# Two attention and expert blocks on one core: order of the second batch's maxima, the routing chain and the expert spreads

## The diff under test

The items are dealt out two in each unit instead of eleven in five units, starting one item further on, and the transpose of the last group's maxima is held back to unit 13 of the second batch. On TensorE, ScalarE and VectorE the routing step of a unit is called ahead of that unit's `pv`, items or maxima instead of behind them; most steps get a unit that is one or two earlier. On ScalarE the copy of a finished group stands ahead of the unit's exponential. The three first spreads are called in units 19, 21 and 23 of the second batch; all spreads of the first batch use one bank, and those of the second another. The scaled tokens move to the part of `pair` that held the first batch's keys, with the hidden activations behind them.

```diff
--- before.py
+++ after.py
@@ -72,11 +72,12 @@
 
 T_NORM0, T_NORM1, T_NORM2, T_NORM3, T_TURN, T_PROJ, T_IN, T_GATE, T_PICK, T_COMB, T_NEXT = range(11)
 
-UNIT_PE = {1: (0, T_NORM0), 3: (0, T_NORM1), 4: (0, T_NORM2), 5: (0, T_NORM3), 7: (0, T_TURN), 9: (0, T_PROJ),
-           11: (1, T_NORM0), 13: (0, T_IN), 15: (0, T_GATE), 17: (0, T_COMB), 18: (1, T_NORM1), 21: (1, T_NORM2)}
-UNIT_ACT = {8: (0, T_PROJ), 13: (0, T_IN), 15: (0, T_GATE), 18: (0, T_COMB)}
-UNIT_DVE = {1: (0, T_NORM0), 3: (0, T_NORM1), 4: (0, T_NORM2), 5: (0, T_NORM3), 9: (0, T_PROJ), 11: (1, T_NORM0),
-            12: (0, T_IN), 15: (0, T_GATE), 16: (0, T_PICK), 18: (1, T_NORM1), 21: (1, T_NORM2)}
+UNIT_PE = {0: (0, T_NORM0), 1: (0, T_NORM1), 2: (0, T_NORM2), 5: (0, T_NORM3), 6: (0, T_TURN), 8: (0, T_PROJ),
+           10: (1, T_NORM0), 13: (0, T_IN), 14: (0, T_GATE), 16: (1, T_NORM1), 18: (0, T_COMB), 21: (1, T_NORM2)}
+UNIT_ACT = {6: (0, T_PROJ), 13: (0, T_IN), 15: (0, T_GATE), 18: (0, T_COMB)}
+UNIT_DVE = {0: (0, T_NORM0), 1: (0, T_NORM1), 2: (0, T_NORM2), 5: (0, T_NORM3), 8: (0, T_PROJ), 10: (1, T_NORM0),
+            12: (0, T_IN), 14: (0, T_GATE), 15: (0, T_PICK), 16: (1, T_NORM1), 21: (1, T_NORM2)}
+UNIT_SPREAD = {19: 0, 21: 1, 23: 2}
 
 TAIL_PE = {(0, 1): T_TURN, (0, 3): T_PROJ, (3, 0): T_IN, (3, 2): T_GATE, (5, 2): T_COMB}
 TAIL_ACT = {(0, 1): T_PROJ, (2, 2): T_NEXT, (3, 0): T_IN, (4, 0): T_GATE, (5, 2): T_COMB}
@@ -187,8 +188,8 @@
         NH = 2 * HC
         NEC = 3
         pair = sb("pair", [P, 2 * (NH + NEC), T], F32R)
-        hid_h, hid_l = pair[:, 0:NH], pair[:, NH:2 * NH]
-        ec_h, ec_l = pair[:, 2 * NH:2 * NH + NEC], pair[:, 2 * NH + NEC:]
+        ec_h, ec_l = pair[:, 0:NEC], pair[:, NEC:2 * NEC]
+        hid_h, hid_l = pair[:, 2 * NEC:2 * NEC + NH], pair[:, 2 * NEC + NH:]
         keys = pair[:, 0:12].rearrange("p (b n) t -> p b (n t)", b=NB)
         kz = keys[:, :, 0:H * TKP].rearrange("p b (q g k) -> p b q g k", q=HQ, g=HG)
         kz_t = keys[:, :, H * TKP:H * TKP + HQ * P].rearrange("p b (q g k) -> p b q g k", q=HQ, g=HG)
@@ -404,13 +405,14 @@
             ITEMS += part
         ITEMS.append(("max", NM - 1))
         FIRST = 6
-        ALONE = ITEMS.index(("max", 0)) + 6
-        PER_UNIT = (3, 2, 2, 2, 2)
+        LAST_MAX = UNITS_ALL - HG - 3
+        ALONE = ITEMS.index(("max", 0)) + 7
+        PER_UNIT = (2, 2, 2, 2, 2)
 
         def items_upto(u):
 
             a, i = divmod(u + 1, HG + 1)
-            return min(len(ITEMS), ALONE + a * sum(PER_UNIT) + sum(PER_UNIT[:i]))
+            return min(len(ITEMS) - (u < LAST_MAX), ALONE + a * sum(PER_UNIT) + sum(PER_UNIT[:i]))
 
         def items_after(u):
             return range(items_upto(u - 1) if u >= 0 else 0, items_upto(u))
@@ -430,7 +432,7 @@
             return bank[ITEM_BANK[ITEMS.index((kind, m))]]
 
         def spread_bank(n):
-            return XP[1][1] if n < 2 or n >= E else XP[0][1]
+            return XP[n // E][1]
 
         def pv_done(u):
 
@@ -787,22 +789,21 @@
             for i in range(1, FIRST):
                 item(i)
             for u in range(-1, UNITS_ALL + LAG + 1):
+                m, late = divmod(u - LAG - 1, HG + 1)
+                if late == HG and m >= 0:
+                    group_out(m)
                 if 0 <= u < UNITS_ALL:
                     exps(u)
+                if u - UPB in UNIT_ACT:
+                    tail(*UNIT_ACT[u - UPB])
+                if u - UPB in UNIT_SPREAD:
+                    scaled_hi(UNIT_SPREAD[u - UPB])
                 if u < UNITS_ALL:
                     for i in items_after(u):
                         if i >= FIRST:
                             item(i)
-                m, late = divmod(u - LAG - 1, HG + 1)
-                if late == HG and m >= 0:
-                    group_out(m)
-                if u - UPB in UNIT_ACT:
-                    tail(*UNIT_ACT[u - UPB])
-                if u in (UNITS_ALL, UNITS_ALL + 2):
-                    scaled_hi((u - UNITS_ALL) // 2)
             for c in range(HC):
                 hidden(0, c)
-            scaled_hi(2)
             for n in range(NB * E):
                 for i in range(HC + 1):
                     if (n, i) in TAIL_ACT:
@@ -1016,7 +1017,8 @@
                     pe.wait_ge(o_ev_ready, b * HQ + hq + 1)
                     if b == 1:
 
-                        pe.wait_ge(*((o_f_ready, 1), (gap_ready, 1), (comb_f_ready, 1), (ec_ready, 2))[hq])
+                        if hq < 3:
+                            pe.wait_ge(*((o_f_ready, 1), (gap_ready, 1), (comb_f_ready, 1))[hq])
                     if b == 0 and hq < 2:
                         wait_item(LAST[TB[hq]])
                     if hq >= 2:
@@ -1059,9 +1061,10 @@
                 if e == 0:
                     pe.wait_ge(comb_f_ready, b + 1)
                     pe.wait_ge(pick_ready, 1)
-                pe.wait_ge(*((ec_ready, n) if n else (o_normed, HQ + 2)))
-                if n == 2:
-                    pe.wait_ge(o_ev_ready, NB * HQ)
+                if n:
+                    pe.wait_ge(ec_ready, n)
+                else:
+                    wait_item(LAST[XP[0][1]])
                 pe.matmul(bank[spread_bank(n)][:], pick_e[:, e], comb_f[:, b], start=True, stop=True)\
                   .then_inc(comb_b_mm, 1)
 
@@ -1086,6 +1089,8 @@
                 if e == 0 and c == 0:
 
                     pe.wait_ge(b2_ready, 1)
+                    if b == 0:
+                        pe.wait_ge(o_ev_ready, NB * HQ)
                     for k in range(3):
                         pe.matmul(y, b2_part[:, k], comb_f[:, b], start=k == 0, stop=False)
                 g = n * HC + c
@@ -1107,19 +1112,18 @@
             for u in range(-1, UNITS_ALL + LAG):
                 if 0 <= u < UNITS_ALL:
                     st(u)
+                if u - UPB in UNIT_PE:
+                    tail(*UNIT_PE[u - UPB])
+                if u - UPB in UNIT_SPREAD:
+                    comb_spread(UNIT_SPREAD[u - UPB])
                 if u >= LAG:
                     pv(u - LAG)
                 if u < UNITS_ALL:
                     for i in items_after(u):
                         item(i)
-                if u - UPB in UNIT_PE:
-                    tail(*UNIT_PE[u - UPB])
-                if u in (UNITS_ALL, UNITS_ALL + 2):
-                    comb_spread((u - UNITS_ALL) // 2)
             for c in range(HC):
                 up(0, c)
             tail(1, T_NORM3)
-            comb_spread(2)
             for n in range(NB * E):
                 for i in range(2 * HC):
                     if (n, i) in TAIL_PE:
@@ -1425,6 +1429,10 @@
                    .then_inc(res_ready, 1)
 
             for u in range(-1, UNITS_ALL + LAG):
+                if u - UPB in UNIT_DVE:
+                    tail(*UNIT_DVE[u - UPB])
+                if u - UPB in UNIT_SPREAD:
+                    scaled(UNIT_SPREAD[u - UPB])
                 if u < UNITS_ALL:
                     for i in items_after(u):
                         kind, m = ITEMS[i]
@@ -1432,14 +1440,9 @@
                             maximum(m)
                         elif kind == "proj":
                             query_lo(m)
-                if u - UPB in UNIT_DVE:
-                    tail(*UNIT_DVE[u - UPB])
-                if u in (UNITS_ALL, UNITS_ALL + 2):
-                    scaled((u - UNITS_ALL) // 2)
             hidden_lo(0)
             tail(1, T_NORM3)
             hidden_lo(1)
-            scaled(2)
             for n in range(NB * E):
                 for i in range(HC + 2):
                     if (n, i) in TAIL_DVE:
```

## The computation

```python
def _L1_xattn_ref(q, kv, key_padding_mask, Wq, bq, Wkv, bkv, Wo, bo):   # H = 16 heads, HD = 8
    Q = (q @ Wq + bq).reshape(Bc, Tq, H, HD).transpose(0, 2, 1, 3)
    K, V = (kv @ Wkv + bkv).reshape(Bc, Tk, 2, H, HD).transpose(2, 0, 3, 1, 4)
    attn = jnp.einsum('bhqd,bhkd->bhqk', Q, K) * HD ** -0.5
    attn = jax.nn.softmax(jnp.where(key_padding_mask[:, None, None, :], -jnp.inf, attn), axis=-1)
    out = jnp.einsum('bhqk,bhkd->bhqd', attn, V).transpose(0, 2, 1, 3).reshape(Bc, Tq, Dm)
    return out @ Wo + bo

def _L1_ffn_ref(x, Wg, bg, W1, b1, W2, b2):                             # E = 8 experts
    probs = jax.nn.softmax(xf @ Wg + bg, axis=-1)
    w, idx = jax.lax.top_k(probs, 2)
    w = w / jnp.sum(w, axis=-1, keepdims=True)
    comb = jnp.sum(jax.nn.one_hot(idx, E) * w[..., None], axis=1)
    h = jax.nn.relu(jnp.einsum('nd,edh->enh', xf, W1) + b1[:, None, :])
    y = jnp.einsum('enh,ehd->end', h, W2) + b2[:, None, :]
    return jnp.einsum('end,ne->nd', y, comb)

x = x + _L1_xattn_ref(_layernorm(x), ctx_1024, mask, ...)
x = x + _L1_ffn_ref(_layernorm(x), ...)
```

## Baseline

| what | value |
|---|---|
| time, median of 3 runs | 211.48 us (211.44 to 211.64) |
| time of the profiled execution | 210.78 us |
| span of the profile | 208.9 us |
| TensorE (PE) busy | 165.1 us, 79% of the span |
| VectorE (DVE) busy | 130.4 us, 62% |
| ScalarE (ACT) busy | 109.0 us, 52% |
| GpSimd (POOL) busy | 65.3 us, 31% |
| chain that ended last, by engine | PE 60%, DVE 27%, ACT 5% |

### One profiled run, no edit

How to read it: one execution, slowest core, us unless ns; L and a number is a source line. 1 busy time by engine, 2 the same in 40 slices (tenths; PEclk the granted TensorE clock), 3 DMA queues, 4 the chain that set the end, 5 groups by cost and what they waited for, 6 DMA issues and landing times.

```text
span 208.9 us, 2327 instructions
## 1 busy us (share of the span) xinstructions
PE 165.1 (79%) x669; PEld 99.2 (47%) x669; DVE 130.4 (62%) x414; ACT 109.0 (52%) x196; POOL 65.3 (31%) x87
## 2 busy tenths in 40 slices
PE   0938992059951797999988977889999998999993
PEld 0414471024321346755545444243676666576781
DVE  6895899943138267877677743622596876556651
ACT  2635588347831533877774474252446534656441
POOL 6670923461424002422220002004153414424220
PEclk9985588558997695799999999555999999999999
DMA  5797300000000000000000000000000000000001
GB/s 183 220 334 187 106 2 0 2 2 3 0 0 2 0 0 0 0 0 3 0 0 0 3 0 2 0 2 0 3 0 0 0 0 3 0 0 32 18 0 50
DMA packets 4559, 6.03 MB, mean 29 GB/s; under 512 B 412, under 2 KB 3268, under 8 KB 4548
## 3 DMA queue, kind: packets, MB, share of 16 engines
q1 hardware_dynamic: 3984, 5.47, 8.7%
q10 hardware_dynamic: 564, 0.43, 0.7%
HBM read 5.37 MB, written 0.52 MB: 28 GB/s over the span
## 4 chain that ended last, share of the span: by engine, by line
PE 60%; DVE 27%; ACT 5%; issue 4%; DMA 1%; POOL 0%; DVEq 0%; ACTq 0%
PE bank L956 4%; PE bank L1094 4%; DVE nmax L1329 4%; DVE stats L1150 4%; PE bank L1079 4%; PE bank L1008 3%; PE bank L1080 3%; PE bank L906 3%; PE bank L988 3%; PE bank L1081 3%; PE bank L1005 3%; PE bank L1096 3%; PE bank L1095 3%; PE bank L824 3%; DVE a_n L1161 3%
## 5 line engine op out<-in xcount | busy, mean ns | idle before, releaser
L569 POOL TENSOR_TENSOR pair<-early,pair 128x512 fp32r<-128x512 f32 x16 | 20.5, 1283 | 46.5 <-ACT pair L774 46.5
L1417 DVE SCALAR_TENSOR_TENSOR pair<-bank,pair 128x512 fp32r<-128x512 f32 x32 | 21.6, 689 | 21.1 <-ACT pair L781 20.9
L1329 DVE TENSOR_REDUCE nmax<-bank 128x2 f32<-128x308 f32 x64 | 26.7, 470 | 8.7 <-PE bank L956 8.4
L749 ACT ACTIVATE prob<-bank 128x512 f32<-128x512 f32 x40 | 23.3, 599 | 16.3 <-PE bank L988 16.1
L774 ACT ACTIVATE pair<-early 128x512 fp32r<-128x512 f32 x16 | 10.1, 632 | 25.3 <-DVE early L1413 25.3
L824 PE MATMUL bank<-ident,a_n 128*128 128x128 f32 x40 | 8.1, 338 | 18.1 <-DVE a_n L1161 16.7
L956 PE MATMUL bank<-pair,q_s 97*128 97x308 f32 x64 | 20.4, 388 | 2.4 <-DVE nmax L1329 1.3
L484 POOL TENSOR_TENSOR rstd<-vare,m_half 128x4 f32<-128x4 f32 x10 | 11.0, 1099 | 35.2 <-DVE vare L1155 28.1
L781 ACT ACTIVATE pair<-bank 128x512 fp32r<-128x512 f32 x32 | 18.7, 595 | 5.3 <-PE bank L1081 4.3
L495 POOL TENSOR_TENSOR w_l<-w_s,w_h 128x512 fp32r<-128x512 f32 x8 | 10.2, 1275 | 35.2 <-DVE nm_part L1340 26.4
L988 PE MATMUL bank<-q_s,pair 112*128 112x512 f32 x40 | 18.8, 482 | 0.1
(11 more groups left out here) (214 smaller groups left out, 322.2 us busy)
## 6 DMA issues: line engine op xcount, KB each, us to landing
w_s<-in_w SPq DMA_DIRECT2D x1, 1024.0 KB, 7.0
prob<-in_w SPq DMA_DIRECT2D x1, 1024.0 KB, 12.4
x_t<-in_x SPq DMA_DIRECT2D x2, 256.0 KB, 3.1
wf_s<-in_w_ffn SPq DMA_DIRECT2D x1, 512.0 KB, 5.3
row<-in_rows SPq DMA_DIRECT2D x1, 452.0 KB, 4.0
wc_s<-in_w_ctx ACTq DMA_DIRECT2D x1, 256.0 KB, 3.8
out_x<-x SPq DMA_DIRECT2D x1, 256.0 KB, 2.1
out_x<-x SPq DMA_DIRECT2D x2, 128.0 KB, 1.8
```

The costliest lines, as they stand in the source:

```text
L569: pool.tensor_tensor(ec_l[:, n % NEC], ec[:, n % NEC], ec_h[:, n % NEC].bitcast(F32), ALU.subtract).then_inc(ec_lo, 1)
L749: nc.scalar.activation(prob[:, u % NPR], bank[ST[u % 3]][:], ACT.Exp).then_inc(prob_ready, 1)
L1329: dve.tensor_reduce(nmax[:, b, q, j, g:g + 2], item_bank("score", n)[:, 0:2 * TK].rearrange("p (h k) -> p h k", k=TK), AX.X, ALU.max, nega ...
L1417: dve.scalar_tensor_tensor(out=hid_l[:, g % NH], in0=bank[RING[g % 4]][:], scalar=0.0, in1=hid_h[:, g % NH].bitcast(F32), op0=ALU.max, op1 ...
```

## Forecast, written ahead of the run

TensorE's in-order queue was taken to bound the kernel from the second batch's attention to the first expert matmul; 1.5 us of shorter waits plus 3.5 us of shorter low clock made 5.0 us, so 206.5 us, range 203.0 to 210.8.

## Measured

The edit saved 3.8% of the run time.

| | before | after |
|---|---|---|
| median | 211.56 us (211.44 to 212.62, 4 runs) | 206.01 us (202.89 to 206.25, 4 runs) |
| ratio | | 0.962, 95% interval 0.9534 to 0.9707 |
| profiled execution, its span | 210.78 us, 208.9 us | 202.89 us, 201.0 us |
| TensorE busy | 165.1 us | 160.4 us |

The change is faster.

The account below looks back on a forecast made before the run.

Parts of the forecast that it names:

- shorter low clock: On TensorE from 130 us on: the low clock should start later and be half as long, worth 3.5 us.
- Low clock as a cost: TensorE from 130 us on: 13.4 us of work at granted clock 0.50 to 0.51 would be about 6.7 us at full clock.
- filler: Scores and maxima reaching three units further on TensorE, to make the low clock start later and last half as long, worth 3.5 us.
- The wait for the combination: TensorE's 0.99 us wait for the gate's combination: stays, as four units of thin attention work do not cover VectorE's small operations.
- The first two waits: TensorE's waits of 0.87 us for a ScalarE copy and 1.19 us for the normalised input: shrink by 1.5 us together.
- The strongest other way: Low clock moves onto first experts, score products wait behind long routing operations on VectorE: about 213 us; slower 0.12.

## Looking back

### Why the prediction was right, and where its steps were wrong

The prediction named 206.5 us, 203.0 to 210.8, as 1.5 us of shorter waits and 3.5 us of shorter low clock. The median is 206.01 us. That it comes so close is partly luck, as three of its four runs were at a lower mean clock. Compared like with like the gain is larger: the ratio of 0.962 (0.9534 to 0.9707) is about 8 us, and the two profiled spans differ by 7.9 us. The sum was too small, and the reason given for its main term was not the right one.

**Main cause.** From the first batch's gate product (the matmul that scores the experts) to the first expert product TensorE needed 15.08 us before and 9.86 us after, 5.2 of the 7.6 us that are saved up to the first expert. Before, it ran nearly all of this part at half clock and waited in it for the combination weights, on which VectorE works 3.82 us; after, it ran it at full clock. The change puts the gate one unit earlier, in unit 14, and the combination one unit later, in unit 18, and moves a normalisation of the other batch in between, so that attention products cover VectorE's time. With these units alone put into the kernel before, that wait of 0.99 us became 0, the time at half clock fell from 17.0 to 3.4 us, this part took 10.65 us, and the kernel 206.26 instead of 211.15 us. With them alone taken out of the changed kernel the wait grew from 0.65 to 3.34 us, 6.8 us at half clock came back, this part took 13.74 us, and the kernel 209.79 us.

**Low clock as a cost: right.** The prediction read 13.4 us of TensorE work at a granted clock of 0.50 to 0.51 (the 1.2 GHz level) as up to 6.7 us. Between 120 and 150 us the clock after is 1.00 (the 2.4 GHz level). The same kernel before with 14 repeated score products in place of its pauses, and nothing else changed, kept the clock at 1.00 and took 207.87 instead of 212.37 us, with more work. The Trainium skill, "TensorE: Matmul & The Clock Gate", section "Part 1: The HAM clock gate", names these two levels, says that the low one is the default and that activity lifts it. The traces agree on the two levels: 512-column products follow each other every 0.43 us at clock 0.5 and every 0.23 us at 1.0, and the page's figures are 426.7 and 215.7 ns, the second a little below what the trace shows.

**Its size: too small, though its price was too high.** The prediction took the low clock to be half as long, worth 3.5 us (half of its 6.7 us is 3.4). It went altogether. But 6.7 us was too high a price, as TensorE waits longer at full clock: the same products in the same order, in the kernel before with only the new dealing of items, took 11.02 us at full clock against 15.08 us, so 4.1 us less, while the waits among them grew from 1.58 to 3.15 us. To this comes the low clock that reached into the first experts: from their first product to the end of the span it takes 63.1 instead of 64.6 us.

**What removes it: the step that failed.** The prediction gave the credit to filler, the score products and maxima dealt out over more units. With the old dealing put back into the changed kernel the time was 204.58 us, the wait for the combination stayed at 0.65 us and the clock at 1.00: the change does not need the new dealing. Put alone into the kernel before, the new dealing kept the full clock in the one execution that was profiled (203.88 us), but its three other runs took 209.1 to 210.87 us at lower mean clocks. What the gain hangs on is the work between gate and combination, as the two runs with the gate units alone show.

**The wait for the combination: misread.** The prediction kept this wait, since "four units of thin attention work do not cover the gate's small VectorE operations", and gave their new distance no share in the gain. The wait fell from 0.99 to 0.65 us, but the 0.99 us misled: TensorE was at half clock there and its work filled time that it would have waited at full clock. With the gate units of before and the clock at 1.00 when the wait began, the same place waited 2.34 us (kernel before with the new dealing of items) and 3.34 us (changed kernel with old gate units). So by these two runs the pause to be covered was 2.3 to 3.3 us, and the distance from gate to combination, in units, is what the prediction should have counted.

**The first two waits: nearly right.** They were to shrink by 1.5 us together. The projection's wait of 0.87 us went, and that of the layer norm's transposes fell from 1.19 to 0.92 us, so 1.14 us.

**The strongest other way did not come.** The low clock did not move onto the first experts, where the clock is 1.00, and score products waiting behind long routing operations on VectorE cost 0.49 us at one place after. It is a real danger of the call order, though: with all routing steps in their old units but still called first in them, one such wait took 2.23 us.

**What the prediction did not count.** The other 2.4 of the 7.6 us lie ahead of the gate product, which comes 54.06 us after the first score product before and 51.66 us after it in the changed kernel. Among what went there are waits of TensorE for VectorE's maxima between 105 and 116 us, 0.67, 0.19, 0.62 and 0.47 us before, a stretch that the prediction did not look at. The new gate units alone leave this part as it was (54.13 us). The new dealing alone brings it to 51.49 us, and the changed kernel without the new dealing has 51.81 us. So here the dealing is enough, and so is the rest of the change (call order, earlier units, earlier spreads), whose parts were not separated.

**Open.** It is not settled which pause brings the low clock. In the kernel before the clock was at 0.50 from 130.5 us on, while the wait for the combination began only at 133.3 us. So that wait did not start the low clock there; that it made it last is argued from the 3.4 us that the low clock took where this wait was gone. In the changed kernel with the old gate units the clock fell within the wait of 3.34 us, at 133.0 us. A pause of 2.34 us brought no low clock in one execution, and pauses of 1.19 us before and 1.18 us with the new gate units were followed by it. The three runs after at the lower mean clock were not profiled, so it is shown only for one execution of the changed kernel, and for one with the old dealing put back, that the low clock is gone.

### What to carry to other kernels

Where an engine that works in order waits for a chain on another engine, measure that chain in full (here 3.82 us) and count the work placed between its two ends at full clock; the wait row of an execution at low clock shows only what is left. A low granted clock costs at most its busy time times the share that is missing, and less where the engine then waits for others: here half of 13.4 us would be 6.7 us, and the same products at full clock took 4.1 us less. How long it lasts differed with what followed: in one execution it was back in 3.4 us, with a full stretch behind the fall, and in another it took 17.0 us, with three more pauses (0.99, 0.34 and 0.25 us). Before crediting one part of a change, put that part back alone: here the new dealing of the items was not missed when it was taken out, and four routing steps in other units gave 4.4 of the 7.6 us when they were put into the kernel before.

### What the runs showed of the hardware

The granted clock is not the same in every execution of the same code. Up to the first score product all eight programs issue the same work, but from 70 to 80 us two of the profiles were granted 0.50 throughout, and in them the first score product came at 78.8 and 79.3 us; in the other six the clock rose to 1.00 between 72 and 75 us, and it came at 75.2 to 77.6 us. This moved the first score product by up to 4.1 us ahead of anything that was changed. The Trainium skill, "TensorE: Matmul & The Clock Gate", section "Part 1: The HAM clock gate", calls the point at which the clock changes variable from run to run. These traces agree that it varies: one of the six came to 1.00 at 75 us, another at 72 us, and two not before 80 us.
